# One softmax scaling moved from GpSimd to VectorE, a multiply moved behind three halvings, and the last expert's two products on one engine

## The chip, the cores and the metric

The kernel runs on all eight cores of one Trainium2 chip, four on each of its two dies. Each core works on 4 of the 32 images and no core waits for another. The metric is the device time in microseconds (us) of the slowest core. PE is TensorE, DVE is VectorE, ACT is ScalarE, POOL is GpSimd, and SP issues the transfers.

## The reference, cut to what matters

```python
# x: 32 images of 64 channels x 64 x 64; patches of 4 x 4 pixels give 256 tokens of 16 pixels
h = reduce_feats + aggre @ proj_w.T + proj_b         # attention of each token over its own 16 pixels
#   attn  = softmax over the 16 pixels of (q * scale) . k,  8 heads
#   aggre = sum over the 16 pixels of attn * v
y1 = mh_ssm(layernorm(h), forward weights)           # state space scan over 256 tokens, 8 heads, 16 states
y2 = mh_ssm(flip(layernorm(y1)), backward weights)   # the same, over the flipped tokens
h = h + flip(y2) + gelu(depthwise_conv(layernorm(h)))
# mixture of 16 experts, all computed, weighted by the renormalised two best of a softmax
h = h + sum_e dispatch[e] * ((silu(x @ w1[e]) * (x @ w2[e])) @ w3[e]),   x = layernorm(h)
```

## The kernel before, in words

A core holds its four images as two steps of two images. The two images of a step lie on the 128 partitions (64 channels each), and the 16 pixels of 256 tokens along the columns, 4096 columns in four chunks of 1024. Each engine has one list of work, written out by hand in the order in which it runs, and semaphores order the engines among each other. Nothing plans at run time: an instruction that waits holds up everything behind it in its engine's list.

**Attention.** For each step, TensorE projects values and keys, VectorE multiplies keys by queries, and TensorE sums to scores. VectorE scales the scores, takes their maximum and subtracts it (`centre_scores`, L506), ScalarE exponentiates, VectorE sums (`sum_exp`) and inverts the sum (`invert_den`, L516). GpSimd's `weigh_prob(s)` has two multiplies: of the exponentials by the pixels' inverse deviation into `gain` (L250), and of `gain` by the inverse sum (L253). ScalarE rounds the result to 16 bits (`prob_high`, L324), VectorE keeps the rounding's rest beside it (`split_prob`, L463), and TensorE spreads it over the channels (`spread_prob`). VectorE multiplies the values by it in four chunks (`weigh_v`, L471). The 16 pixels are then summed by halvings: the first one partly on GpSimd (`halve_early`, L258), the rest on VectorE (`halve_first`, L486), then three more (`halve_v`, L479). TensorE projects the sum (`finish`, L676), and VectorE adds it to `h` (`finish`, L493).

**The tower.** Four scan runs follow: forward for images of step one and two, backward for both. In the lists of the attention, calls of `tower_first(k)` put the beginning of run one between the pieces of step two; `tower_rest` holds all the rest. In a run there are 16 states in 8 pairs. For each pair, TensorE spreads the input over the states (`spread_dx`, L857 with three matmuls for each of the first four states, L861 behind them), VectorE multiplies it by B (`inject`, L1309), ScalarE makes the decays from what SP's transfers landed (L1138), VectorE scans (`scan`, L1317), GpSimd multiplies by C (L1254) and TensorE sums. `inject` of a pair needs that pair's `spread_dx`; a scan needs its `inject` and its decays. Between the first and the second pair of run one, VectorE has `scale(1)` (L1299): it finishes the layer norm of run two's input. It hangs on TensorE's centring (L816), ScalarE's square, TensorE's variance (L822) and ScalarE's logarithm and exponential (L1073). TensorE does the gate branch of run one (L832) before that centring, and the centring needs `finish(1)` of VectorE.

**The experts.** 16 experts for each of two halves of the tokens, so n goes from 0 to 31. TensorE makes both hidden products (L935), ScalarE applies silu to the first (L1167), GpSimd multiplies it by the dispatch weight (`weigh_act`, L1268), VectorE multiplies by the second (`gate_hidden`, L1406), and TensorE projects out (L943) into a bank in which it is summed. After the last one VectorE adds the sum to `h` (L1410), and SP writes it out.

Of the kernel before, what the change touches and what calls it, by code (L numbers as in the profile page):

```python
# [21 lines left out]
ALU = mybir.AluOpType  # L22
# [6 lines left out]
N = STRIDE * STRIDE  # L29
# [6 lines left out]
EXPERTS, HID = 16, 128  # L36
# [121 lines left out]
def attention_and_tower(core, xin, params, bsel, rsel, psel, weights, out):  # L158
# [52 lines left out]
    with nc.Block() as block:  # L211
# [17 lines left out]
        @block.gpsimd  # L229
        def _(pool):  # L230
            def mean(s, par):

                for c in range(KCH):
                    pool.wait_ge(S(f"x_in{s}_{c}"), 16)
                pool.wait_ge(S("rf_sum"), s)
                x = xt[par]
                pool.tensor_tensor(mean_t, x[:, 0:8 * T], x[:, 8 * T:16 * T], ALU.add).then_inc(S("mean_part"), 1)  # L237
                for i, n in enumerate((4, 2)):
                    pool.wait_ge(S("mean_part"), 3 * s + i - 2)
                    pool.tensor_tensor(mean_t[:, 0:n * T], mean_t[:, 0:n * T], mean_t[:, n * T:2 * n * T], ALU.add)\  # L240
                        .then_inc(S("mean_part"), 1)
                pool.wait_ge(S("mean_part"), 3 * s)
                pool.wait_ge(S("q_mm"), s)
                pool.wait_ge(S("h_base"), s)
                pool.tensor_tensor(rf, mean_t[:, 0:T], mean_t[:, T:2 * T], ALU.add).then_inc(S("rf_sum"), 1)

            def weigh_prob(s):

                pool.wait_ge(S("s_exp"), s + 1)
                pool.tensor_tensor(gain, prob[s], rstd[s], ALU.mult).then_inc(S("gain"), 1)  # L250
                pool.wait_ge(S("gain"), s + 1)
                pool.wait_ge(S("inv_den"), s + 1)
                pool.tensor_tensor(by_n(prob[s]), by_n(gain), bcast_n(rden, N), ALU.mult).then_inc(S("prob"), 1)  # L253

            def halve_early(s, c):
                pool.wait_ge(S("av"), KCH * s + c + 1)
                early = by_n(v[s])[:, :, c * TQ:(c + 1) * TQ]
                pool.tensor_tensor(early[:, 0:8], early[:, 0:8], early[:, 8:16], ALU.add).then_inc(S("av_half"), 1)  # L258

            mean(1, 1)  # L260
            weigh_prob(0)
            for c in range(EARLY_HALVES[0]):
                halve_early(0, c)
            weigh_prob(1)
            pool.wait_ge(S("h_out"), 1)
            pool.memset(by_seq(t.decay)[:, :, 0:1], 0.0).then_inc(tower_sem("starts"), 1)
            for c in range(EARLY_HALVES[1]):
                halve_early(1, c)
            tower_gpsimd(pool, core, t, tower_sem)
# [111 lines left out]
        def _(dve):  # L381
# [76 lines left out]
            def split_prob(s):  # L458

                dve.wait_ge(S("prob_hi"), s + 1)  # L460
                if s > 0:
                    dve.wait_ge(S("a_mm"), KCH * s)
                dve.scalar_tensor_tensor(prob16, hi, p("dup"), prob[s], ALU.mult, ALU.add).then_inc(S("prob16"), 1)  # L463
# [48 lines left out]
            def invert_den(s):  # L512
                dve.wait_ge(S("s_den"), s + 1)
                if s > 0:
                    dve.wait_ge(S("prob"), s)
                dve.reciprocal(rden, den).then_inc(S("inv_den"), 1)  # L516

            tower_first, tower_rest = tower_vector(dve, core, t, tower_sem)
            scale_weights()
            fold()  # L520
# [38 lines left out]
            tower_first(0)  # L559
            sum_exp(1)  # L560
            invert_den(1)
            split_prob(1)
            tower_first(1)
            weigh_v(1, 0)
# [3 lines left out]
            weigh_v(1, 3)  # L568
            tower_first(3)
            halve_first(1)  # L570
            tower_first(4)
            halve_v(1, 1)
            halve_v(1, 2)
            halve_v(1, 3)
            finish(1)
            tower_rest()

        @block.tensor
        def _(pe):
# [138 lines left out]
            spread_prob(1, 3)  # L718
            tower_first(6)
            finish(1)  # L720
            tower_rest()


# [69 lines left out]
def wide(view, n, w):  # L793

    at = n * WIDE % view.shape[-1]
    return view[:, at:at + w * WIDE]
# [6 lines left out]
def tower_tensor(pe, core, t, S):  # L803
# [143 lines left out]
    def first(k):  # L947

        if k == 0:
            centre(0)  # L950
        if k == 1:
            variance(0)
        if k == 2:
            project_in(0, "xi")
        if k == 3:
            project_xi(0, "dtp")
        if k == 4:
            project_xi(0, "b")
        if k == 5:
            project_xi(0, "c")  # L960
        if k == 6:
            spread_dx(0, 0)
            spread_dx(0, 1)

    def rest():
# [278 lines left out]
def tower_gpsimd(pool, core, t, S):  # L1244
# [25 lines left out]
    for r in range(4):  # L1270
        at = POOL_AT[r]
        for i, (k, w) in enumerate(PIECES):
# [7 lines left out]
                part_low(r + 1)  # L1280
            if i == at.get("conv"):
                add_conv()
    for n in range(2 * EXPERTS):
        weigh_act(n)


def tower_vector(dve, core, t, S):
# [113 lines left out]
    def gate_hidden(n):  # L1401
# [3 lines left out]
            dve.wait_ge(S("expert_mm"), n - HIDDENS + 1)  # L1405
        dve.tensor_tensor(t.hidden[n % HIDDENS], t.h2_bank[n % 4], t.act_h[n % ACTS], ALU.mult).then_inc(S("hidden"), 1)  # L1406

    def add_experts(j):
        dve.wait_ge(S("expert_mm"), EXPERTS * (j + 1))
        dve.tensor_tensor(half(h, j), t.y_bank[j][:, 0:T], half(h, j), ALU.add).then_inc(S("y_added"), 1)  # L1410
# [15 lines left out]
    def rest():  # L1426
# [36 lines left out]
                sum_dispatch(1)  # L1463
            gate_hidden(e)
        for e in range(EXPERTS):
            gate_hidden(EXPERTS + e)
            if e == LAG + 1:
                add_experts(0)
        add_experts(1)

    return first, rest
# [177 lines left out]
```

## Time and profile before

| what | us |
| --- | --- |
| median of three runs | 279.23 (277.54 to 285.47) |
| the profiled execution | 278.14 |
| its span, slowest core | 276.3 |
| its spans, all cores | 270.0 to 276.3 |
| busy: TensorE matmuls, VectorE, GpSimd, ScalarE | 209.7, 200.0, 156.4, 145.6 |
| the chain that ended last | TensorE 35%, VectorE 26%, issue 10%, GpSimd 8%, ScalarE 5% |

The span counts from the first to the last instruction of a core; the time of the execution has a little more around it. Busy times overlap, so they say which engine is loaded but not which one sets the end. For that one reads, stretch by stretch, which engine has no idle time, and what released the others.

### The profile page before, as it was taken

What the parts mean: (1) busy time and instruction counts of PE and PEld (TensorE: products, weight loads), DVE (VectorE), ACT (ScalarE), POOL (GpSimd) and SP (SyncE); (2) the same over time, 40 slices, a digit from 0 to 9 for tenths busy, and PEclk for the clock granted to TensorE, in tenths of its full rate; (3) what the DMA queues carried; (4) which work ended last, traced back from release to release, by engine and by line L of the source; (5) the groups of instructions that cost most, each with busy time, mean ns of one, the idle gap of its engine ahead of it and who ended that gap; (6) DMA issues with size and microseconds to landing.
All of it is one profiled execution on the core that took longest, in us unless ns stands there. A gap on an engine that the chain in (4) does not pass through costs nothing.

```text
span 276.3 us, 2682 instructions; the slowest of 8 cores (270.0 to 276.3 us)
## 1 busy us (share of the span) xinstructions
PE 209.7 (76%) x806; PEld 72.0 (26%) x810; DVE 200.0 (72%) x222; ACT 145.6 (53%) x224; POOL 156.4 (57%) x99
## 2 busy tenths in 40 slices
PE   0899989888466876579549884778069899999991
PEld 0534343224113421114102320113002233233320
DVE  0436597796486999999988999999997457444441
ACT  1374761168843697956963697445601185333330
POOL 0007433504140479977399639976368457777771
PEclk9999988999857999597957997597755999999999
DMA  6999200000059745897079924996004824554400
GB/s 120 305 289 317 114 0 0 1 0 4 35 155 223 174 106 151 154 246 163 26 175 203 233 68 108 212 238 147 0 5 132 249 78 156 157 168 164 141 0 20
DMA packets 12146, 36.18 MB, mean 131 GB/s; under 512 B 1348, under 2 KB 3684, under 8 KB 11876
## 3 DMA queue, kind: packets, MB, share of 16 engines
q1 hardware_dynamic: 12132, 36.01, 49.6%
q8 instruction: 6, 0.10, 0.2%
q14 instruction: 8, 0.07, 0.1%
HBM read 33.06 MB, written 1.38 MB: 125 GB/s over the span
## 4 chain that ended last, share of the span: by engine, by line
PE 35%; DVE 26%; issue 10%; POOL 8%; ACT 5%; POOLq 1%; DVEq 0%; ACTq 0%
PE psum L935 12%; DVE arena L1317 9%; PE psum L943 6%; DVE psum L1309 6%; PE psum L639 4%; POOL arena L1254 3%; PE psum L890 3%; PE psum L857 3%; DVE arena L471 2%; DVE arena L479 2%; PE psum L585 1%; PE psum L832 1%; ACT arena L1138 1%; PE psum L883 1%; POOL arena L1042 1%
## 5 line engine op out<-in xcount | busy, mean ns | idle before, releaser
L1254 POOL TENSOR_TENSOR arena<-arena 128x1024 f32<-128x1024 f32 (+1 forms) x36 | 75.6, 2116 | 35.2 <-DVE arena L1317 33.5
L1317 DVE TENSOR_TENSOR_SCAN arena<-arena,psum 128x1024 f32<-128x1024 f32 (+1 forms) x36 | 73.3, 2045 | 3.7 <-DVE psum L1309 1.6
L1138 ACT ACTIVATE arena<-arena,neg_a 128x510 f32<-128x510 f32 x64 | 41.8, 709 | 19.9 <-DMA arena<-dt_rows 19.5
L1268 POOL TENSOR_TENSOR arena<-arena 128x512 f32<-128x512 f32 x32 | 40.4, 1268 | 16.0 <-ACT arena L1167 16.0
L1309 DVE TENSOR_TENSOR psum<-psum,arena 128x1024 f32<-128x1024 f32 x32 | 38.7, 1211 | 3.2 <-PE psum L857 2.5
L1406 DVE TENSOR_TENSOR arena<-psum,arena 128x512 f32<-128x512 f32 x32 | 21.9, 689 | 25.0 <-POOL arena L1268 24.3
L935 PE MATMUL psum<-arena,w_raw 64*128 64x512 f32 x128 | 37.7, 670 | 0.0
L1167 ACT ACTIVATE arena<-psum 128x512 f32<-128x512 f32 x32 | 19.0, 597 | 34.8 <-PE psum L935 34.8
L890 PE MATMUL psum<-arena,pack 128*32 128x512 f32 x128 | 26.3, 799 | 8.8 <-POOL arena L1254 8.8
L861 PE MATMUL psum<-arena,rsel 96*128 96x512 bf16 x48 | 16.6, 431 | 17.1 <-DVE arena L1317 17.1
L857 PE MATMUL psum<-arena,psel 128*128 128x512 bf16 x44 | 15.2, 499 | 10.1 <-POOL arena L1050 4.1
L943 PE MATMUL psum<-arena,w 128*64 128x256 f32 x128 | 20.7, 404 | 1.4 <-DVE arena L1406 1.4
L639 PE MATMUL psum<-arena,wv_folded 128*128 128x512 f32 x32 | 18.2, 704 | 1.1 <-DMA arena<-in_xin 1.1
L237 POOL TENSOR_TENSOR arena<-arena 128x2048 f32<-128x2048 f32 x1 | 4.6, 4564 | 21.6 <-DMA arena<-in_xin 21.6
L639 PE MATMUL psum<-arena,wk_folded 128*128 128x512 f32 x32 | 16.6, 661 | 0.2 <-DVE arena L454 0.2
L250 POOL TENSOR_TENSOR arena<-arena 128x1024 f32<-128x1024 f32 x2 | 4.7, 2360 | 18.6 <-ACT arena L318 18.6
L840 PE MATMUL psum<-arena,pack 128*128 128x512 f32 x24 | 13.3, 657 | 2.1 <-ACT arena L1081 1.4
L935 PEld LDWEIGHTS psum<-arena,w_raw 64*128 64x128 f32 x128 | 10.2, 193 | 14.4 <-issue 13.4
L258 POOL TENSOR_TENSOR arena<-arena 128x512 f32<-128x512 f32 x5 | 6.7, 1349 | 12.1 <-DVE arena L471 12.0
L277 ACT ACTIVATE arena<-arena 128x1024 f32<-128x1024 f32 x8 | 8.4, 1051 | 9.1 <-DMA arena<-in_xin 7.8
L314 ACT ACTIVATE arena<-psum 128x1024 f32<-128x1024 f32 x8 | 8.1, 1016 | 9.6 <-PE psum L639 9.6
L943 PEld LDWEIGHTS psum<-arena,w 128*64 128x64 f32 x128 | 6.4, 134 | 24.5 <-DVE arena L1406 20.6
(166 smaller groups left out, 286.3 us busy)
## 6 DMA issues: line engine op xcount, KB each, us to landing
arena<-dt_rows SPq DMA_DIRECT2D x32, 512.0 KB, 7.4
arena<-d_rows SPq DMA_DIRECT2D x14, 512.0 KB, 3.7
arena<-in_xin SPq DMA_DIRECT2D x8, 512.0 KB, 12.1
arena<-arena SPq DMA_DIRECT2D x12, 128.0 KB, 5.3
pack<-in_params SPq DMA_DIRECT2D x1, 1178.0 KB, 17.8
w_raw<-in_wmoe SPq DMA_DIRECT2D x1, 1024.0 KB, 19.2
dt_rows<-arena SPq DMA_DIRECT2D x4, 256.0 KB, 2.0
arena<-d_rows SPq DMA_DIRECT2D x4, 256.0 KB, 4.1
```

What stands on the lines that cost most here:

```text
L639: mm = pe.matmul(dst[:, b * BANK:(b + 1) * BANK], weights, source[:, b * BANK:(b + 1) * BANK], start=True, stop=True)
L857: mm = pe.matmul(wide(t.dx_bank, n, 1), core.psel[:, 128 * k:128 * k + 128], t.parts[part], start=(part == 0), stop=(part == 2))
L890: mm = pe.matmul(t.y_bank[r % 2][32 * m:32 * m + 32, :], p("ysel", 32 * j, 32), wide(t.state, 4 * quad + m, 1), start=False, stop=(j == 3))
L935: pe.matmul(bank[n % len(bank)], core.w_raw[side, e * HID:(e + 1) * HID], t.tokens[j][side, :], start=True, stop=True) .then_inc(S(name), 1)
L943: mm = pe.matmul(t.y_bank[j][64 * q:64 * q + 64, 0:T], core.w3[:, 64 * e:64 * e + 64], t.hidden[n % HIDDENS][:, q * T:(q + 1) * T], start= ...
L1138: act.activation(by_seq(wide(t.decay, n, 1))[:, :, 1:T], by_seq(wide(t.landing, n, 1))[:, :, 1:T], ACT.Exp, scale=core.neg_a[:, at:at + 1] ...
L1167: act.activation(t.act_h[n % ACTS], t.h1_bank[n % 2], ACT.Silu).then_inc(S("h1_act"), 1)
L1254: pool.tensor_tensor(part, part, t.cm[r % 2].unsqueeze(1).to_broadcast([128, w, WIDE]), ALU.mult).then_inc(S("ch"), w)
L1268: pool.tensor_tensor(part, part, wide(t.landing, n, 1), ALU.mult).then_inc(S("act_d"), 1)
L1309: dve.tensor_tensor(pair, pair, t.bm[r % 2].unsqueeze(1).to_broadcast([128, 2, WIDE]), ALU.mult).then_inc(S("inject"), 2)
L1317: dve.tensor_tensor_scan(wide(t.state, n, w), wide(t.decay, n, w), wide(t.dx_bank, n, w), 0.0, ALU.mult, ALU.add)\
L1406: dve.tensor_tensor(t.hidden[n % HIDDENS], t.h2_bank[n % 4], t.act_h[n % ACTS], ALU.mult).then_inc(S("hidden"), 1)
```

## The change

`weigh_prob` on GpSimd is split in two. Its first multiply becomes `weigh_exp`; the second stays `weigh_prob`, on GpSimd for step one and on VectorE for step two, behind `invert_den(1)`. On VectorE `tower_first(4)`, which is run one's first `inject`, moves behind the three `halve_v` of step two. On TensorE the second pair of run one's spreads, `spread_dx(0, 1)`, moves from `tower_first(6)` into a new `tower_first(7)` behind `finish(1)`. Of the last expert (n = 31), GpSimd's multiply is dropped, and VectorE's `gate_last` does both: the second hidden product by the dispatch weight, then by silu's result.

```diff
@@ GpSimd
+            def weigh_exp(s):
+
+                pool.wait_ge(S("s_exp"), s + 1)
+                if s > 0:
+                    pool.wait_ge(S("prob"), s)
+                pool.tensor_tensor(gain, prob[s], rstd[s], ALU.mult).then_inc(S("gain"), 1)
+
             def weigh_prob(s):
 
-                pool.wait_ge(S("s_exp"), s + 1)
-                pool.tensor_tensor(gain, prob[s], rstd[s], ALU.mult).then_inc(S("gain"), 1)
                 pool.wait_ge(S("gain"), s + 1)
                 pool.wait_ge(S("inv_den"), s + 1)
                 pool.tensor_tensor(by_n(prob[s]), by_n(gain), bcast_n(rden, N), ALU.mult).then_inc(S("prob"), 1)
...
             mean(1, 1)
+            weigh_exp(0)
             weigh_prob(0)
             for c in range(EARLY_HALVES[0]):
                 halve_early(0, c)
-            weigh_prob(1)
+            weigh_exp(1)
             pool.wait_ge(S("h_out"), 1)
@@ VectorE
+            def weigh_prob(s):
+                dve.wait_ge(S("gain"), s + 1)
+                dve.wait_ge(S("inv_den"), s + 1)
+                dve.tensor_tensor(by_n(prob[s]), by_n(gain), bcast_n(rden, N), ALU.mult).then_inc(S("prob"), 1)
...
             invert_den(1)
+            weigh_prob(1)
             split_prob(1)
...
             halve_first(1)
-            tower_first(4)
             halve_v(1, 1)
             halve_v(1, 2)
             halve_v(1, 3)
+            tower_first(4)
             finish(1)
@@ TensorE
             finish(1)
+            tower_first(7)
             tower_rest()
...
         if k == 6:
             spread_dx(0, 0)
+        if k == 7:
             spread_dx(0, 1)
@@ GpSimd, experts
-    for n in range(2 * EXPERTS):
+    for n in range(2 * EXPERTS - 1):
         weigh_act(n)
@@ VectorE, experts
+    def gate_last():
+
+        n = 2 * EXPERTS - 1
+        part = t.hidden[n % HIDDENS]
+        dve.wait_ge(S(f"d_in{n // 2 % 4}"), 16 * (n // 8 + 1))
+        dve.wait_ge(S("h2_mm"), n + 1)
+        dve.wait_ge(S("expert_mm"), n - HIDDENS + 1)
+        dve.tensor_tensor(part, t.h2_bank[n % 4], wide(t.landing, n, 1), ALU.mult).then_inc(S("h2_d"), 1)
+        dve.wait_ge(S("h2_d"), 1)
+        dve.wait_ge(S("h1_act"), n + 1)
+        dve.tensor_tensor(part, part, t.act_h[n % ACTS], ALU.mult).then_inc(S("hidden"), 1)
...
         for e in range(EXPERTS):
-            gate_hidden(EXPERTS + e)
+            if e < EXPERTS - 1:
+                gate_hidden(EXPERTS + e)
             if e == LAG + 1:
                 add_experts(0)
+        gate_last()
         add_experts(1)
```

## Rows read from the trace of the kernel before

**Rows 1.** Span of core 0 with its mean granted TensorE clock.

```profile
core 0: 276.3 us, clock 0.875
```

**Rows 2.** VectorE's waits (total, times, longest), 90 to 235; its busy time, 94 to 210.

```profile
DVE psum L1309 <- PE psum L857: 0.7, 1, 0.7
DVE psum L1309 <- PE psum L861: 0.7, 1, 0.7
...
94.00:210.00 116.00, 109.18 (x90) 0.80 0.59 138
```

**Rows 3.** Timeline around scaling step two's probabilities: start, length, engine, line, [idle before <-releaser].

```profile
62.95 1.23 DVE L506 TENSOR_TENSOR arena<-arena 128x1024 f32<-128x1024 f32 x1
67.28 0.55 DVE L516 RECIPROCAL arena<-arena 128x64 f32<-128x64 f32 x1
67.98 2.35 POOL L253 TENSOR_TENSOR arena<-arena 128x1024 f32<-128x1024 f32 x1 [0.27 <-DVE arena L516]
68.20 1.28 ACT L1185 ACT_TABLE_LOAD   x1
70.36 1.06 ACT L324 ACTIVATE arena<-arena 128x1024 f16<-128x1024 f32 x1 [0.87 <-POOL arena L253]
71.44 1.28 DVE L463 SCALAR_TENSOR_TENSOR arena<-arena,pack 128x1024 f16<-128x1024 f16 x1 [3.61 <-ACT arena L324]
```

**Rows 4.** Timeline of core 0, from the first halving of step two to scale(1).

```profile
81.22 1.22 DVE L486 TENSOR_TENSOR arena<-arena 128x1024 f32<-128x1024 f32 x1
81.35 0.13 PEld L857 LDWEIGHTS psum<-arena,psel 128*128 128x128 bf16 x2 [3.10 <-DVE arena L1050]
84.23 1.23 DVE L1309 TENSOR_TENSOR psum<-psum,arena 128x1024 f32<-128x1024 f32 x1 [1.80 <-PE psum L857]
85.37 2.40 DVE L479 TENSOR_TENSOR arena<-arena 128x1024 f32<-128x1024 f32 x3
87.83 1.22 PE L676 MATMUL psum<-arena,pack 128*128 128x256 f32 x2 [2.39 <-DVE arena L479]
88.84 1.91 PE L832 MATMUL psum<-x_norm,pack 128*128 128x256 f32 x4
89.08 0.42 DVE L493 TENSOR_TENSOR h<-psum,h 128x256 f32<-128x256 f32 x1 [1.31 <-PE psum L676]
90.55 0.77 PE L816 MATMUL psum<-h,pack 128*128 128x256 f32 x2
93.39 0.42 DVE L1299 SCALAR_TENSOR_TENSOR x_norm<-psum,arena 128x256 f32<-128x256 f32 x1 [0.57 <-ACT arena L1073]
...
84.00:85.00 1.00, 1.00 (x6) 0.97 1.21 204
```

**Rows 5.** The same stretch on core 3 (timeline, and clock of one stretch), one row of core 1.

```profile
80.87 5.30 PE L857 MATMUL psum<-arena,psel 128*128 128x512 bf16 x12 [2.20 <-DVE arena L1050]
87.35 0.70 PE L676 MATMUL psum<-arena,pack 128*128 128x256 f32 x2 [1.17 <-DVE arena L479]
87.88 1.03 PE L832 MATMUL psum<-x_norm,pack 128*128 128x256 f32 x4
88.75 0.59 PE L816 MATMUL psum<-h,pack 128*128 128x256 f32 x2
90.97 0.42 ACT L1073 ACTIVATE arena<-arena 128x256 f32<-128x256 f32 x1
86.00:87.00 1.00, 0.17 (x1) 0.00 (x0) 0.93 (x3) 0.21 (x1) 0.00 (x0) 0.71 1.12 242
...
78.83 2.76 PE L857 MATMUL psum<-arena,psel 128*128 128x512 bf16 x12 [2.20 <-DVE arena L1050]
```

**Rows 6.** Timeline of the last two experts.

```profile
268.57 0.69 DVE L1406 TENSOR_TENSOR arena<-psum,arena 128x512 f32<-128x512 f32 x1 [0.95 <-POOL arena L1268]
268.86 1.27 POOL L1268 TENSOR_TENSOR arena<-arena 128x512 f32<-128x512 f32 x1 [0.37 <-ACT arena L1167]
270.22 0.69 DVE L1406 TENSOR_TENSOR arena<-psum,arena 128x512 f32<-128x512 f32 x1 [0.95 <-POOL arena L1268]
```

## The prediction

> **What bounds the kernel now.** I first read the spans of the cores. The time is that of the slowest core: core 0, which spans 276.3 us [rows 1]. The profiled execution took 278.14 us, 1.84 more than core 0's span. Then I read VectorE's waits from 90 to 235 us and its busy time from 94 to 210: it works 109.18 of 116.00 us, and its longest waits on TensorE inside the four scan runs are two of 0.7 [rows 2]. So from the second scan on VectorE sets the pace, and whatever starts that scan earlier moves everything behind it. Before it, the waits of VectorE add up to real time: 3.61 us ahead of splitting step two's probabilities, 1.80 ahead of run one's first multiply, 1.31 ahead of adding step two's projection, 0.57 ahead of scaling the normed input of run two [rows 3 to 5]. In the last expert stage TensorE is the bound; only the very last expert hangs on the chain ScalarE, GpSimd, VectorE, TensorE. So there are three places.
>
> **Place A, the scaling by the inverse sum.** GpSimd waits for VectorE's reciprocal, which starts at 67.28 and takes 0.55, and multiplies from 67.98 to 70.33 (2.35). ScalarE's rounding to 16 bits starts at 70.36. On VectorE the same shape, 1024 columns with a broadcast factor, is the centring of the scores, 1.23 us [rows 3]. It can start at 67.86 (its other input is GpSimd's first multiply, which had ended 0.27 before 67.98, at 67.71, so VectorE's queue does not wait for it) and ends at 69.09. ScalarE is not free then: its table load from 68.20 ends at 69.48. So the rounding starts at 69.50 instead of 70.36, **0.86 less**; of the 1.24 that the multiply saves, 0.38 is lost to the table load. What is late next is ScalarE itself: the rounding, four operations of run one's step size and the copy of the last value chunk follow each other there, and all move by 0.86. Nobody queued on VectorE behind the new multiply suffers, as VectorE waited there for 3.61 us. GpSimd's memset and its halvings come behind a shorter queue; the halvings wait for VectorE's products, which also come 0.86 earlier. SP's queue keeps its order: its transfers for run one hang on the step size and move by 0.86 too.
>
> **Place B, the order around run one's first multiply.** Now: VectorE halves at 81.22, waits until 84.23 for six spreading matmuls, multiplies, halves three times from 85.37 (2.40), and TensorE projects at 87.83 [rows 4]. New: the three halvings follow the first at once. With A, the first starts at 80.36. The halvings' input is VectorE's own, so they start at about 81.61 and end at 84.01, and TensorE projects at 84.07 instead of 87.83, 3.76 earlier. VectorE multiplies from 83.95 to 85.1 (the six spreads are done by then), and adds the projection at 85.1 instead of 89.08; the first scan follows. This is not yet the gain. The second scan stands behind the scaling of run two's input, and that behind TensorE: projection, now six spreading matmuls which used to be ahead of it, four matmuls of the gate branch, centring, ScalarE's square, variance, ScalarE's root. The cost of that chain is at one of two clocks, and I need both.
> At half clock (1.2 GHz, granted 0.50): 1.01 from projection to gate branch and 1.71 to the next free slot for the centring, which starts in effect at 90.55; from there 2.84 to the scaling at 93.39 [rows 4]. Six spreads are half of core 3's 5.30, so 2.65 [rows 5]. Sum 84.07 + 1.01 + 2.65 + 1.71 + 2.84 = 92.28, 1.11 less than 93.39.
> At full clock (2.4 GHz, granted 1.00): 87.35 to 87.88 is 0.53, then 0.87 to 88.75, then 2.67 to 0.03 after the root that ends at 91.39; six spreads are half of core 1's 2.76, so 1.38 [rows 5]. Sum 84.07 + 0.53 + 1.38 + 0.87 + 2.67 = 89.52, 3.87 less.
> Which clock? Core 0 began its spreads at 81.35 at half clock (its first record is missing, the weight load shows it [rows 4]) and was granted 0.97 in 84 to 85, so it rose some 2.7 us in. Core 3 began at 80.87 and was granted 0.71 in 86 to 87, so it rose at 86.6, 5.7 in [rows 5]. On core 0 the clock then fell again in the 2.39 us in which TensorE stood idle before the projection. The new order has spreads from 80.49, a pause of about 0.9, and then unbroken work, so I expect a rise as in those two rows. A rise as early as core 0's falls before the projection: 3.87. A rise 5.7 in, at 86.2, leaves the projection and 2.55 of the spreads at half clock: 86.99 when the spreads end, 90.53 at the scaling, 2.86 less. Middle for core 0: 3.4, A's 0.86 within it.
> The other cores gain less, because core 0 had the worst clock there. From first spread to scaling it took 12.04 us, core 3 10.86. The new order takes 9.03 to 10.04 by the two cases. For a core like 3 that is 0.8 to 1.8, plus 0.86: 2.2 in the middle. The time is that of a slowest core, which may be of either kind; I take 2.8.
> The Trainium skill, "TensorE: Matmul & The Clock Gate", Part 1 on the clock gate, says that the activity monitor runs on its own time and not from the kernel's start, so that the point of rise differs from run to run. Rows 5 agree, 2.7 us on one core and 5.7 on another; by that rule alone the sum is anything from the half clock's 1.11 to 3.87.
>
> **Place C, the last expert.** VectorE's product of the last but one starts at 268.57, so VectorE is free at 269.26. GpSimd's multiply of the last one runs from 268.86 to 270.13 and VectorE's own from 270.22 to 270.91 [rows 6]. New: two VectorE multiplies of 0.69 each, the first from about 269.26, the second behind it with a gap of 0.02 to 0.05, done at 270.67. ScalarE's result is there by 268.86, when GpSimd starts on it, and the matmul's is older. **0.25 less**, and the projection, the last sum and the output transfer follow as before. Two extra operands from SBUF cost nothing here that I can see, as GpSimd is idle.
>
> **The sum.** 2.8 + 0.25 = 3.0 us. Against the profiled execution: 278.14 - 3.0 = 275.1. The runs shown are 277.54, 279.23, 285.47 and the profiled 278.14; the one at 285.47 stands far out, and the mean of the other three is 278.3. Forecast 278.3 - 3.0 = **275.3 us**, which is 1.4% below the median of 279.23. A measurement of this kernel tells about 2% from no change, 5.6 us, so I call this within 2%.
>
> **Rivals.**
> *The clock stays low through the reordered chain* (slower than before). Removing the idle time does not make the clock rise in time; six spreads at half clock now stand between projection and scaling, where they used to run in a shadow. With half clock up to the scaling, centring and variance cost 0.5 more each (1.22 against 0.70 for such a pair [rows 4, 5]): 92.28 + 1.0 - 80.49 = 12.8 us from first spread to scaling, against core 3's 10.86. That is 1.9 lost, less 0.86 and 0.25: 0.8 slower, 279.1 us. It decides from where the rise is later than about 8 us after the first spread. For it: from 74 to 86.6 core 3 stayed at half clock through much work. Against it: rises 2.7 and 5.7 in.
> *VectorE becomes the bound already there.* If the chain on TensorE is shorter than summed, the scaling starts when VectorE is ready. Now it is ready at 93.39 - 0.57 = 92.82, 3.74 after it began to add the projection [rows 4]; so 85.10 + 3.74 = 88.84. That is 4.55 + 0.25 = 4.8 less, 273.5 us. Against it: even full clock gives 89.52.
> *Later waits take it back.* VectorE waits 0.7 twice on TensorE near 143 and 148 [rows 2]. If these hang on the clock and not on VectorE's own pace, up to 1.4 of 3.0 is lost: 276.7 us. Against: what releases them follows GpSimd's products of the scans.
> *Place A does nothing:* ScalarE or the copy of the value chunk behind it is late anyway. Then 2.1 are left: 276.2 us. The row of the table load speaks for 0.38 only.
>
> **How the numbers follow.** Forecast 0.55 (own range 274.0 to 276.5, the two rise cases on either kind of core and 0.3 to 0.5 us between executions); clock low 0.15; VectorE bound 0.05; taken back 0.15; A nothing 0.10. Leaving out no more than 2 in 10, the range is 273.0 to 278.6. The lower end takes in the VectorE bound, the upper end most of the case in which half the gain goes and runs are as spread as those shown, and a part of the low clock's. Faster by over 2% needs below 273.6: 0.07, all of the VectorE bound and a little of the forecast with lucky draws of the clock. Slower by over 2% needs over 284.8, which no case reaches by its mechanism: 0.03 for a median that catches executions like that of 285.47. Within 2%: 0.90.
>
> **What would show it.** A: ScalarE's rounding follows the table load within 0.05 us, VectorE's wait before the split is near 1.5 instead of 3.61 (3.61 less 1.23 and 0.86). B: no idle time of VectorE between the four halvings and the multiply, the projection 3.7 us after the first halving starts instead of 6.6, the adding of the projection 4.8 after it instead of 7.9, but 8.7 to 9.8 from the first halving to the scaling, with VectorE waiting about 0.5 to 2 us there on ScalarE's root. C: two VectorE multiplies back to back at the end. From the scaling to VectorE's last product it stays at 270.22 - 93.39 = 176.8 us, less C's share. The forecast is wrong if the clock is still half when the gate branch starts, or if those 176.8 us grow by a microsecond or more.

## The result, and the profile after

The changed kernel takes 275.99 us (median of 15 runs, 274.74 to 277.43), the kernel before 277.70 beside it. The ratio is 0.9929 with a 95% interval of 0.9909 to 0.9949: 2.0 us less, between 1.4 and 2.5. It is a gain, and one within 2%.

The slowest core of the profiled execution is core 2. Its timeline at place A answers to [rows 3] (start, length, engine, line, operation, and in brackets the idle time before and what ended it; VectorE's new multiply is L527):

```profile
67.14 0.55 DVE L522 RECIPROCAL arena<-arena 128x64 f32<-128x64 f32 x1
67.80 1.23 DVE L527 TENSOR_TENSOR arena<-arena 128x1024 f32<-128x1024 f32 x1
68.06 1.28 ACT L1199 ACT_TABLE_LOAD   x1
69.36 1.06 ACT L330 ACTIVATE arena<-arena 128x1024 f16<-128x1024 f32 x1
70.45 1.28 DVE L469 SCALAR_TENSOR_TENSOR arena<-arena,pack 128x1024 f16<-128x1024 f16 x1 [1.43 <-ACT arena L330]
```

The rounding stands right behind the table load, at 69.36, although its input is there at 69.03 (67.80 and 1.23). VectorE's wait before the split is 1.43 us instead of 3.61.

Place B on the same core, which answers to [rows 4]:

```profile
80.15 1.22 DVE L492 TENSOR_TENSOR arena<-arena 128x1024 f32<-128x1024 f32 x1
80.29 2.61 PE L870 MATMUL psum<-arena,psel 128*128 128x512 bf16 x6 [2.56 <-DVE arena L1064]
81.48 2.41 DVE L485 TENSOR_TENSOR arena<-arena 128x1024 f32<-128x1024 f32 x3
83.80 1.22 DVE L1323 TENSOR_TENSOR psum<-psum,arena 128x1024 f32<-128x1024 f32 x1
83.94 1.22 PE L688 MATMUL psum<-arena,pack 128*128 128x256 f32 x2 [1.04 <-DVE arena L485]
84.95 2.62 PE L870 MATMUL psum<-arena,psel 128*128 128x512 bf16 x6
85.20 0.43 DVE L499 TENSOR_TENSOR h<-psum,h 128x256 f32<-128x256 f32 x1 [0.17 <-PE psum L688]
87.41 1.03 PE L845 MATMUL psum<-x_norm,pack 128*128 128x256 f32 x4
90.94 0.42 DVE L1313 SCALAR_TENSOR_TENSOR x_norm<-psum,arena 128x256 f32<-128x256 f32 x1 [2.00 <-ACT arena L1087]
```

The four halvings and the multiply are now without a gap, TensorE projects 3.79 us after the first halving instead of 6.61, and the waits of 1.80 and 1.31 have become 0 and 0.17. In their place VectorE waits 2.00 us for ScalarE's root. Both groups of six spreads run at half clock here; the clock rises 7.0 us after the first of them began. Place C, which answers to [rows 6]:

```profile
265.41 0.69 DVE L1420 TENSOR_TENSOR arena<-psum,arena 128x512 f32<-128x512 f32 x1 [0.95 <-POOL arena L1282]
266.02 0.68 DVE L1429 TENSOR_TENSOR arena<-psum,arena 128x512 f32<-128x512 f32 x1
266.74 0.69 DVE L1432 TENSOR_TENSOR arena<-arena 128x512 f32<-128x512 f32 x1
...
268.18 0.42 DVE L1436 TENSOR_TENSOR h<-psum,h 128x256 f32<-128x256 f32 x1 [0.75 <-PE psum L956]
```

Two products of VectorE stand back to back, and the last one starts 1.33 us after the last but one expert's product instead of 1.65: 0.32 less.

To see where the time went I measured four stretches on every core of each profiled execution, from the timelines: from VectorE's reciprocal of step two to the first halving (A lies in it), from there to the scaling of run two's input (B), from there to the start of the last scan (no edit lies in it), and from there to the last sum (C). Means over eight cores, in us; the last column counts the cores whose TensorE clock was granted in full all the way from 31 to 33.5 us after the scaling, which the experiments will explain.

| kernel | to halving | to scaling | to last scan | to last sum | full at 31 |
| --- | --- | --- | --- | --- | --- |
| before | 13.93 | 11.15 | 115.72 | 61.32 | 5 of 8 |
| changed | 12.89 | 9.56 | 116.60 | 61.15 | 0 of 8 |

The two places ahead of the scans gave 1.04 and 1.59, the end 0.17. The stretch in which nothing was changed grew by 0.88. Together that is 1.9 less, close to the measured gain. The two are not the same thing: these are means over cores in one execution, and the time is that of the slowest core. One execution is a small sample, too; the changed kernel's profiled one, 274.74, was the fastest of its 15. But the spans of the eight cores, averaged over all executions except the few in which one die ran long at a lower clock, tell the same: 273.1 us before (25 executions, beside the experiments) and 271.3 changed (15), 1.8 less. So about a third of what the edited stretches gained was given back in the scan runs, and the experiments had to find out by what.

### The profile page after: what moved, and what is told of

It is laid out like the page before. It is cut to its first block, busy times and chain, and to the rows that moved or that the text cites. A ratio compares the mean times of both kernels' runs of the same rounds, so it can differ in the third digit from the quotient of the medians.

```text
span 272.6 us, 2687 instructions; the slowest of 8 cores (268.6 to 272.6 us)
## 1 busy us (share of the span) xinstructions
PE 209.7 (77%) x810; PEld 71.5 (26%) x810; DVE 202.0 (74%) x224; ACT 145.5 (53%) x224; POOL 153.0 (56%) x97
## 3 DMA queue, kind: packets, MB, share of 16 engines
HBM read 33.06 MB, written 1.38 MB: 126 GB/s over the span
## 4 chain that ended last, share of the span: by engine, by line
PE 33%; DVE 21%; issue 9%; ACT 8%; POOL 7%; DMA 6%; DVEq 0%; POOLq 0%; SPq 0%; ACTq 0%
PE psum L948 12%; PE psum L956 6%; DVE arena L1331 6%; DMA arena<-dt_rows 5%; PE psum L651 4%; DVE psum L1323 3%; POOL arena L1268 3%; PE psum L903 2%; DVE arena L477 2%; ACT arena L1152 2%; PE psum L870 2%; PE psum L845 2%; DVE arena L485 2%; POOL arena L1049 1%; PE psum L597 1%
## 5 line engine op out<-in xcount | busy, mean ns | idle before, releaser
L1282 POOL TENSOR_TENSOR arena<-arena 128x512 f32<-128x512 f32 x31 | 39.2, 1270 | 15.3 <-ACT arena L1181 15.0
L1420 DVE TENSOR_TENSOR arena<-psum,arena 128x512 f32<-128x512 f32 x31 | 21.1, 689 | 24.0 <-POOL arena L1282 22.3
L870 PE MATMUL psum<-arena,psel 128*128 128x512 bf16 x48 | 17.8, 530 | 8.9 <-POOL arena L1064 3.3
L853 PE MATMUL psum<-arena,pack 128*128 128x512 f32 x24 | 13.9, 685 | 1.4 <-ACT arena L1095 1.4
L263 POOL TENSOR_TENSOR arena<-arena 128x512 f32<-128x512 f32 x5 | 6.7, 1347 | 13.9 <-DVE arena L477 13.8
L948 PEld LDWEIGHTS psum<-arena,w_raw 64*128 64x128 f32 x128 | 10.2, 193 | 14.2 <-issue 13.2
L956 PEld LDWEIGHTS psum<-arena,w 128*64 128x64 f32 x128 | 6.4, 134 | 24.2 <-DVE arena L1420 19.9
```

The lines of the kernel that those rows point to most:

```text
L870: mm = pe.matmul(wide(t.dx_bank, n, 1), core.psel[:, 128 * k:128 * k + 128], t.parts[part], start=(part == 0), stop=(part == 2))
L948: pe.matmul(bank[n % len(bank)], core.w_raw[side, e * HID:(e + 1) * HID], t.tokens[j][side, :], start=True, stop=True) .then_inc(S(name), 1)
L956: mm = pe.matmul(t.y_bank[j][64 * q:64 * q + 64, 0:T], core.w3[:, 64 * e:64 * e + 64], t.hidden[n % HIDDENS][:, q * T:(q + 1) * T], start= ...
L1282: pool.tensor_tensor(part, part, wide(t.landing, n, 1), ALU.mult).then_inc(S("act_d"), 1)
```

## The experiments

**A alone, B alone, C alone, and the changed kernel again.** Each of the first three is the kernel before with one part of the diff shown above.

```diff
# A alone
+            weigh_exp(1)           # GpSimd, first product; the second on VectorE:
             invert_den(1)
+            weigh_prob(1)
             split_prob(1)
# B alone: VectorE's inject(0, 0) behind the halvings, TensorE's spread_dx(0, 1) behind finish(1)
# C alone: weigh_act(31) dropped, gate_last on VectorE
```

> The kernel before with place A alone: VectorE scales step two's probabilities. Theory 1 (the gain is ScalarE's earlier rounding and holds to the end): from VectorE's reciprocal to the first halving of step two 13.0 us on average over the cores instead of 13.93, from that halving to the scaling of run two's input 11.1 as before, time 0.9 us less than the kernel before, ratio 0.997. Rival (A matters only together with the new order, because the idle time ahead of run one's first multiply swallows it): halving to scaling grows by what A gives, time as before, ratio 1.000. For the steady part, from that scaling to the last scan: if its growth by 0.9 us in the changed kernel comes from the reordering, it is 115.7 here; if it comes from the draw of TensorE's clock, anything from 115 to 117.

Measured: ratio 0.9945 (0.9923 to 0.9967), 276.10 us.

> The kernel before with place B alone: three halvings ahead of run one's first multiply, second pair of spreads behind the projection. Theory 1: reciprocal to first halving 13.93 as before; halving to scaling 9.2 to 10.8, mean 9.6, instead of 11.15; the time is 1.6 us less less what the steady part gives back, ratio 0.994 to 0.997. Rival (TensorE's clock falls in the new pause between spreads and projection more often when A does not move the rest): halving to scaling 11.8 on several cores, ratio 1.000 or above. Steady part, scaling to last scan: if its growth to 116.6 is the work of the reordering, 116.6 here too and 115.7 with A alone; if it is the clock's draw, no such pattern.

Measured: ratio 1.0000 (0.9978 to 1.0022), 277.77 us.

> The kernel before with place C alone: both products of the last expert on VectorE. Theory 1: only the last microseconds differ: from the last but one product's start to the last sum's start 2.84 us instead of 3.09, time 0.25 us less, ratio 0.999, which is at the edge of what can be told. Rival (VectorE's second product waits longer for the first than 0.05 us, or the DMA-fed operand is late): no gain or a loss of up to 0.3 us. Its steady part is that of the kernel before, untouched by any edit ahead of it: a mean over the cores away from 115.7 by 0.5 or more would show how much the clock's draw alone moves it.

Measured: ratio 0.9999 (0.9973 to 1.0025), 277.59 us.

> The changed kernel once more, for a second trace. If the steady part from scaling to last scan is longer for a reason in the code, it is again 116.4 to 116.8 on average over the cores, and all cores wait 0.6 and 0.75 us on TensorE's spreads 50 and 54 us after the scaling. If the growth of 0.9 us was the clock's draw in one execution, it falls back towards 115.7 and some cores show neither wait. Ratio 0.993.

Measured: ratio 0.9918 (0.9890 to 0.9946), 275.12 us.

| kernel | to halving | to scaling | to last scan | to last sum | full at 31 |
| --- | --- | --- | --- | --- | --- |
| A alone | 12.99 | 11.77 | 115.86 | 61.33 | 6 of 8 |
| B alone | 13.89 | 11.06 | 116.71 | 61.59 | 0 of 8 |
| C alone | 13.89 | 11.17 | 115.78 | 60.95 | 7 of 8 |
| changed, again | 12.98 | 9.55 | 116.69 | 61.11 | 0 of 8 |

A alone shortens its stretch by the 0.9 us expected, and its time falls by 1.5. Its trace does not show the whole of that: the stretch to the scaling is 0.6 longer than before, as six cores have 11.9 to 12.2 us there where only one had before. So in this execution the rival, by which the wait behind swallows A, came true for the most part. The execution was the slowest of seven (276.85); over all seven the mean span of the cores is 1.0 us less than before (272.1), which is what the theory said. The 1.5 is that of the slowest cores.

B alone gives nothing. One trace shows both reasons. On five of its eight cores the rival came true that the clock stays low: 11.8 to 12.0 us from the first halving to the scaling. Core 5 of B alone:

```profile
82.50 1.22 DVE L486 TENSOR_TENSOR arena<-arena 128x1024 f32<-128x1024 f32 x1
86.30 1.22 PE L676 MATMUL psum<-arena,pack 128*128 128x256 f32 x2 [0.91 <-DVE arena L479]
87.31 2.77 PE L858 MATMUL psum<-arena,psel 128*128 128x512 bf16 x6
89.87 1.91 PE L833 MATMUL psum<-x_norm,pack 128*128 128x256 f32 x4
94.50 0.42 DVE L1301 SCALAR_TENSOR_TENSOR x_norm<-psum,arena 128x256 f32<-128x256 f32 x1 [3.08 <-ACT arena L1075]
```

Six spreads in 2.77 and four matmuls of the gate branch in 1.91 are the half clock's prices, and VectorE waits 3.08 us for the root: all that it gained by halving early. And the second reason is the scan runs, which are as long as in the changed kernel, 116.7. All three traces of the new order have it in the mean over their eight cores, 116.6 to 116.7; the three traces of the old order have 115.7 to 115.9. So the growth comes with B and is no accident of one execution. That C alone has 115.78 takes C out. C's own gain is on the timeline, 0.32 us, and too small for the measured time, whose interval reaches from 0.7 us faster to 0.7 slower.

**TensorE's old order, twice.** The changed kernel, with both pairs of spreads ahead of the projection as before.

```diff
             finish(1)
-            tower_first(7)
             tower_rest()
...
         if k == 6:
             spread_dx(0, 0)
-        if k == 7:
             spread_dx(0, 1)
```

> The changed kernel, but TensorE keeps both pairs of spreads ahead of the projection, as before. Theory 1 (TensorE's work from first spread to scaling is one chain, and the new order only takes an idle piece out of it): twelve spreads in 5.3 us at half clock end 5.4 after the first halving starts, the projection's sum is added at 6.2, VectorE is ready 3.74 later, so halving to scaling is 10.0 us instead of 9.55 in the changed kernel: 0.4 slower than it, ratio to the kernel before 0.993. Rival (moving the second pair of spreads is what made the gain): 11.0 as before, 1.4 slower than the changed kernel. Steady part from scaling to last scan: 116.6 in three traces of the new order, 115.7 to 115.9 in three of the old. If it is TensorE's order ahead of the scaling that shifts where its clock falls, 115.8 here, and the kernel ties or beats the changed one by up to 0.4 us; if it is VectorE's earlier halvings, 116.6.

Measured: ratio 0.9844 (0.9803 to 0.9886), 273.67 us.

> The changed kernel with TensorE's old order once more: VectorE's and GpSimd's edits, and no move of the second pair of spreads. Theory 2 (moving the spreads costs time: it leaves TensorE idle for about 1 us between spreads and projection, its clock then falls at another point of run one, 31 to 34 us after the scaling, which delays run two's step size by 1.2 us and makes VectorE wait 0.6 and 0.75 us on spreads 50 and 54 us after the scaling): again 0.984 to 0.987 to the kernel before, halving to scaling 8.7 to 8.9, scaling to last scan 115.5, and at most two or three of eight cores with those two waits. Rival (the first trace and timing were a lucky draw): 0.991, steady part 116.5, the waits on most cores.

Measured: ratio 0.9831 (0.9776 to 0.9885), 273.61 us. Both intervals lie below both of the changed kernel, and the mean of the two ratios is lower than its by 0.0086, which is 2.4 us. The mean span of the cores says the same, 269.1 and 268.6 against 271.3 of the changed kernel. The move of the spreads, which I had taken as part of the gain, costs about as much as the whole change was measured to gain. (What the second of these expectations calls run two's step size is that of the third run, run three in this text.)

| kernel | to halving | to scaling | to last scan | to last sum | full at 31 |
| --- | --- | --- | --- | --- | --- |
| old TensorE order | 12.97 | 8.82 | 115.50 | 60.98 | 6 of 8 |
| old TensorE order, again | 12.92 | 8.63 | 115.63 | 61.01 | 6 of 8 |

Core 0 of the first of them, around the scaling:

```profile
78.70 1.22 DVE L492 TENSOR_TENSOR arena<-arena 128x1024 f32<-128x1024 f32 x1
78.84 4.45 PE L869 MATMUL psum<-arena,psel 128*128 128x512 bf16 x12 [2.60 <-DVE arena L1062]
83.12 0.59 PE L688 MATMUL psum<-arena,pack 128*128 128x256 f32 x2
83.76 0.42 DVE L499 TENSOR_TENSOR h<-psum,h 128x256 f32<-128x256 f32 x1 [0.18 <-PE psum L688]
87.41 0.41 DVE L1311 SCALAR_TENSOR_TENSOR x_norm<-psum,arena 128x256 f32<-128x256 f32 x1
```

The four traces of the two kernels put 0.8 us of it ahead of the scaling and 1.1 in the scan runs. TensorE fills with spreads the time in which VectorE halves; they do not hold up the scaling there. Twelve take 4.45 us, not the 5.30 of [rows 5], because the clock rises among them; the projection is 0.7 us behind the halvings' end, at full clock, and the scaling has no wait at all: VectorE itself is the bound, 8.71 us after its first halving. My expectation of 10.0 put all twelve at half clock; that is what core 5 of this trace has, with 9.97, and the other seven have 8.4 to 8.7.

**What happens 31 us later.** The next two fences follow the same work on core 0 of the changed kernel (scaling at 86.94) and on core 0 of the old TensorE order (scaling at 87.41). First the changed one: the row with a colon is the 3 us from 31 us after the scaling, with TensorE's busy time and count, granted clock, DMA share and GB/s; then come the projections for run three's input, ScalarE's silu that waits for them, GpSimd's step size for that run, TensorE's sum over states of run two, the last of the three parts of run three's input that GpSimd makes, and two multiplies of VectorE, run two's last and run three's first.

```profile
117.94:120.94 3.00, 2.98 (x7) 0.64 1.04 254
...
120.79 2.59 PE L845 MATMUL psum<-x_norm,pack 128*128 128x256 f32 x8
122.55 0.69 ACT L1095 ACTIVATE arena<-psum,cols 128x512 f32<-128x512 f32 x1 [1.72 <-PE psum L845]
129.15 1.27 POOL L1049 TENSOR_TENSOR arena<-arena 128x512 f32<-128x512 f32 x1 [4.39 <-ACT arena L1120]
134.12 1.94 PE L903 MATMUL psum<-arena,pack 128*32 128x512 f32 x8 [4.06 <-POOL arena L1268]
137.45 1.16 POOL L1064 TENSOR_TENSOR arena<-arena 128x512 bf16<-128x512 f32 x1
137.13 1.23 DVE L1323 TENSOR_TENSOR psum<-psum,arena 128x1024 f32<-128x1024 f32 x1 [0.58 <-PE psum L874]
141.54 1.23 DVE L1323 TENSOR_TENSOR psum<-psum,arena 128x1024 f32<-128x1024 f32 x1 [0.74 <-PE psum L870]
```

```profile
118.41:121.41 3.00, 2.69 (x10) 1.00 0.98 225
...
120.36 1.99 PE L844 MATMUL psum<-x_norm,pack 128*128 128x256 f32 x8
121.53 0.69 ACT L1093 ACTIVATE arena<-psum,cols 128x512 f32<-128x512 f32 x1 [0.77 <-PE psum L844]
128.13 1.27 POOL L1047 TENSOR_TENSOR arena<-arena 128x512 f32<-128x512 f32 x1 [3.12 <-ACT arena L1118]
133.12 1.47 PE L902 MATMUL psum<-arena,pack 128*32 128x512 f32 x8 [2.80 <-POOL arena L1266]
136.44 1.16 POOL L1062 TENSOR_TENSOR arena<-arena 128x512 bf16<-128x512 f32 x1
136.73 1.21 DVE L1321 TENSOR_TENSOR psum<-psum,arena 128x1024 f32<-128x1024 f32 x1
140.54 1.23 DVE L1321 TENSOR_TENSOR psum<-psum,arena 128x1024 f32<-128x1024 f32 x1 [0.17 <-PE psum L869]
```

With the clock at 0.64 the projections start 33.85 us after the scaling, with 1.00 32.95. The silu is at 35.61 against 34.12, the step size at 42.21 against 40.72, the last part at 50.51 against 49.03, and VectorE waits 1.32 us against 0.17, for the spreads of run two's last pair and of run three's first. It is a delay of 1.5 us that passes through TensorE, ScalarE, GpSimd and TensorE and meets VectorE some 16 us after it arose. It reaches run three's first spreads by the three parts, and run two's last by the lists: GpSimd has a multiply by C behind the step size, TensorE's sum over states waits for that multiply (4.06 against 2.80 us) and starts 1.47 later, and the spreads of run two's last pair stand behind that sum. In ten traces, 80 cores, it is the same (of the traces below, those of the centring and of the doubling are not among them): on the 33 whose clock was full from 31 to 33.5 us the step size stood at 40.7 to 41.1 us, and VectorE's waits there were 0 to 0.17 us in sum; on the 47 others it stood at 41.5 to 43.6, and the waits were 0.7 to 1.6. The stretch from the scaling to the last scan is 115.3 us in the mean of the 33 and 116.7 in that of the 47. The two kinds stand side by side in one kernel: the kernel before has 115.2 on its five cores with full clock and 116.6 on the other three. So the growth of 0.88 is that of going from five cores of the fast kind to none: 5/8 of 1.4 is 0.9.

And when is it full? From windows of half a microsecond I read the clock's rises and falls on those 80 cores, relative to the scaling. There is a fall some 12 us ahead of that stretch. On all 33 it was 18.4 to 19.2 us after the scaling, and the last rise ahead of the scaling was 4.7 to 5.5 or 1.3 to 2.0 us before it. On 45 of the 47 it was at 17.2 to 18.4 or at 19.9 to 20.6, and on two at 18.7. The changed kernel's rises stood 5.5 to 6.4 or 3.6 us ahead of its scaling (3.7 on one) on all sixteen cores of its two traces, those of the old TensorE order at 4.7 to 5.5 on fourteen of sixteen, twelve of them with the full clock. At 5.0 to 5.5 a few cores of either kind meet, so it is the offset between the clock's steps and the work that goes with the outcome, not the order as such. That it causes it I have not shown apart from the work itself, as no experiment moved the clock alone.

**B on VectorE alone.** The kernel before with VectorE's move only.

```diff
             halve_first(1)
-            tower_first(4)
             halve_v(1, 1)
             halve_v(1, 2)
             halve_v(1, 3)
+            tower_first(4)
```

> The kernel before with one edit: VectorE's three halvings ahead of run one's first multiply, TensorE's order as before. Theory 2: place B is worth 2.3 us at the scaling (halving to scaling 8.8 instead of 11.15) and keeps it, steady part 115.5 to 115.9; ratio 0.990 to 0.993, where the same edit with TensorE's spreads moved gave 1.000. Rival (VectorE's earlier halvings are as bad without A, because only A puts the start where the clock rises in time): halving to scaling 11 to 12 on several cores and ratio 0.997 to 1.000.

Measured: ratio 0.9945 (0.9906 to 0.9983), 276.29 us. To scaling 9.36, to last scan 116.69, full at 31 on none of eight cores. Against B with TensorE's move, 1.0000, this is 1.5 us better, and the two intervals only just meet, so the move most likely costs without A too. But the stretch from the scaling to the last scan, the steady part of the expectations, did not stay at 115.7 as I expected (one core of 119.9 makes 0.5 of the 1.0): TensorE's old order by itself does not keep the clock full at 31 us when VectorE's halvings are moved. With A beside it, it did on twelve of sixteen cores. Here the rises stood at 3.8 to 4.0, 5.2 and 10.1 to 10.2 us ahead of the scaling.

**The pause filled.** The changed kernel, with six more matmuls on TensorE.

```diff
         if k == 6:
             spread_dx(0, 0)
+            for k in (2, 3):
+                for part in range(3):
+                    pe.matmul(wide(t.dx_bank, k, 1), core.psel[:, 128 * k:128 * k + 128], t.parts[part],
+                              start=(part == 0), stop=(part == 2))
```

> The changed kernel with its pause filled: the six matmuls of the second pair of spreads run ahead of the projection as in the old order, without telling anyone, and once more behind it, where the changed kernel has them. Only TensorE gets six matmuls more. If the unbroken work ahead of the projection is what moves the clock's later falls (theory 2), the steady part falls from 116.6 to 115.5 to 116.0 and the two waits of VectorE vanish on most cores; halving to scaling is then about 10.1, as the chain is six spreads longer at full clock (8.82 and 1.3). Ratio 0.990. Rival (it is where the spreads are counted and who waits for them, not the clock): steady part 116.6 with the two waits on nearly all cores, ratio 0.994 or more.

Measured: ratio 0.9900 (0.9856 to 0.9943), 275.04 us; to scaling 10.10, to last scan 116.16, full at 31 on three of eight cores. The mean to the scaling is the sum's, but by luck: the sum was for full clock, and the cores have 9.4 to 9.7 or 10.9 to 11.0. The steady part lies between the two, and on the three cores with full clock it is 114.8 to 115.5, with no such waits; the other five have them. So filling the pause moves the clock on some cores, and the part of my theory by which unbroken work alone decides falls. A kernel with six useless matmuls on its chain is not slower than the one without.

**The centring ahead of the second spreads.** The changed kernel with one more move.

```diff
-            tower_first(7)
...
         project_in(0, "z")
         centre(1)
+        first(7)
         variance(1)
```

> The changed kernel, with TensorE's second pair of spreads put behind the gate branch and the centring, ahead of the variance, so that it runs while ScalarE squares. Theory 1 (the chain from projection to scaling has two pauses of TensorE of about 0.5 and 0.8 us, and the spreads fit one of them): halving to scaling 8.6 to 8.9 us instead of 9.15 at full clock, and about 11.2 instead of 11.8 where the clock stays at half; 0.4 us faster than the changed kernel at the scaling, ratio to the kernel before 0.990 if the steady part stays at 116.6. Rival (run one's second multiply, which needs these spreads, becomes the late one): VectorE waits ahead of it by 0.5 to 2.5 us and halving to scaling is 9.5 or more, no gain.

Measured: ratio 0.9910 (0.9874 to 0.9946), 275.09 us. On five of eight cores the scaling comes 8.58 us after the first halving and without a wait, as expected, on two 11.24. To last scan it takes 117.68, a microsecond more than the changed kernel, and only one core has the full clock at 31. In this trace the scans lose again what the start wins. It shows them worse than they commonly are, since over all nine executions the cores' mean span is 270.4 us, 0.9 less than the changed kernel's; but the time, that of the slowest core, shows no gain that could be told from none.

**The doubled spreads.** Both kernels with each matmul that spreads a state beyond the fourth issued twice.

```diff
-            pe.matmul(wide(t.dx_bank, n, 1), ..., start=True, stop=True).then_inc(S("dx_mm"), 1)
+            for _ in range(2):
+                mm = pe.matmul(wide(t.dx_bank, n, 1), ..., start=True, stop=True)
+            mm.then_inc(S("dx_mm"), 1)
```

> The changed kernel with each matmul that spreads a state beyond the fourth of a run issued twice, same operands and same result, to keep TensorE busier in the scan runs. If the steady part is longer in the new order because TensorE's clock falls ahead of the first spreads of a run (VectorE waits 0.6 and 0.75 us on them 50 and 54 us after the scaling), the clock falls less often, those waits shrink below 0.3 us, and the steady part is 115.0 or less instead of 116.6. Rival (the waits hang on GpSimd's and ScalarE's parts, not on the clock): waits and steady part stay, 116.6 or more, as the added matmuls, 0.22 to 0.43 us each, fill idle time.

Measured: ratio 0.9932 (0.9897 to 0.9968), 276.03 us; to scaling 10.32, to last scan 116.77.

> The kernel before with the same doubling. If the clock is what sets the difference of the steady parts (115.8 old order, 116.6 new), both kernels have the same steady part with the doubling, 115.0 or less, and the changed kernel with doubling is faster than this one by the full gain ahead of the scaling, 0.95 for A, 1.6 for B and 0.2 at the end, 2.7 us. Rival (the order itself costs 0.9 later on): the difference of 0.9 stays with the doubling and the two kernels are 1.8 to 2.0 us apart.

Measured: ratio 0.9992 (0.9953 to 1.0032), 278.61 us; to scaling 11.30, to last scan 117.14.

This did not do what it was for. Neither kernel came near the 115.0, because on several cores the doubled matmuls ran at half clock themselves and held VectorE up:

```profile
138.89 1.89 PE L875 MATMUL psum<-arena,rsel 96*128 96x512 bf16 x4
...
140.89 1.23 DVE L1325 TENSOR_TENSOR psum<-psum,arena 128x1024 f32<-128x1024 f32 x1 [1.71 <-PE psum L875]
```

That is core 0 of the changed kernel with doubling, and both kernels have this wait of 1.7 on several cores. That the two steady parts are now close, 116.8 and 117.1, fits the view that the difference of 0.9 is not in the order as such; it proves nothing, since a new wait stands in the old one's place. The scaling, 10.32 against 9.56 with no edit ahead of it, shows how far the clock moves that stretch from one execution to the next.

## Why the prediction was right, and where it was not

The range and the sign held: 275.99 against 275.3 forecast, in 273.0 to 278.6. The gain was forecast as 3.0 us and is 2.0. That the time is missed by 0.7 only is in part luck: the forecast started from 278.3, and the kernel before takes 277.70.

*Place A*, 0.86. The mechanism is as told: reciprocal to rounding, table load as the second bound, wait of 1.43 where "near 1.5" was said. The stretch became 1.04 shorter in one trace, 0.95 in the other, as on some cores the spreading matmuls behind it met full clock. Measured alone it gave 1.5 us, with an interval of 0.9 to 2.1.

*Place B*, 2.0 beside A for the core that sets the time. The full clock's sum gave 9.15 us from first halving to scaling (89.52 less 80.36 is 9.16), and 12 of 16 cores of the two traces have 9.15. The late rise was taken as 5.7 us after the first spread, with 10.2; the other four cores have 10.7 to 10.8, their rise being 7.0 after it on core 2. So the chain was right and the clock's draw in it about right. The gain in that stretch was 1.59 on average. Of this little is left in the time: with B and C added to A the kernel is 0.6 us faster than with A alone (0.992 against 0.9945), which the intervals do not tell from nothing.

What this step missed: I costed the second pair of spreads on the chain, behind the projection, at 1.38 to 2.65 us, and never set against it the order that was there. With VectorE's halvings moved ahead, the twelve spreads lie beside them. The rival *VectorE becomes the bound already there* was given 0.05, because "even full clock gives 89.52", and that sum had the moved spreads in it. It is what happens when they are not moved: 88.84 less 80.36 is 8.5 us from the first halving to the scaling, and fifteen of sixteen cores have 8.4 to 8.7.

*Place C*, 0.25: 0.32 on the timeline.

*The step that failed* is "From the scaling to VectorE's last product it stays at 270.22 - 93.39 = 176.8 us". In the mean over the cores it grew from 175.6 to 176.3 with C's share in it, and by 0.88 to the last scan. On core 0, from whose rows I forecast, it did not: 176.8 before, 176.6 changed, and 175.8 on the slowest core of the changed kernel. Core 0 had both waits of [rows 2] already, and so had two other cores; the remaining five had next to none, 0.15 to 0.17, and in the changed kernel every core has one or both. I had taken one core's stretch for that of all, and so did not see that the others had something to lose. The rival "later waits take it back" named the two waits and priced them at up to 1.4. It came true with 0.9 in the mean, by cores that the rows did not show. What I held against it, that their releasers follow GpSimd's products of the scans, is true of the first wait only, and is no defence: the product itself stands behind run three's step size, which hangs on TensorE's clock some 15 us earlier. I had read the busy time of 109 in 116 us as a bound that shifts as one block. It does not, where some of its inputs come over a chain whose length changes with the clock.

The clause on the Trainium skill's page "TensorE: Matmul & The Clock Gate", Part 1, that the monitor runs on its own time, holds in these traces as far as they go: rises of the same kernel stood at different points of the work on different cores, in the changed kernel 5.5 to 6.4 us ahead of the scaling on twelve cores and 3.6 to 3.7 on four. (Of the two rises that the prediction sets beside it, the one 2.7 us in stands in [rows 4].) What I left out was to follow that rule past the stretch in which the order was changed.

## What to carry to other kernels

When a wait in front of work on one engine goes away, ask of every piece that was moved with it what it lay beside before: spreads that held nobody up beside VectorE's halvings cost 2.4 us once they stood behind the projection, 0.8 of it on the chain there and 1.1 in scan runs far behind, by the traces. Split such a change into its engines' parts and time each, because a kernel that is faster as a whole can hold a part that makes it slower; leaving out the move on TensorE gives 273.6 us, 1.6% below the kernel before. Read the stretch that is to stay as it is on every core, not on the slowest alone. And when a stretch with no edit changes its length, look at the granted clock some 15 us before the wait that grew.

## What the runs showed of the hardware that I had not expected

The clock's rises and falls, counted from one instruction of the work, do not spread evenly from core to core and run to run. They fall on a few offsets, and in these traces, one or two for each kernel, the offsets go with the kernel: 0 of 32 cores of the four traces with TensorE's new order, or with VectorE's move alone, had full clock 31 us after the scaling, against 18 of 24 of the kernels with the old order on both engines and 12 of 16 with A, VectorE's move and TensorE's old order. The two variants of the changed kernel stand between, three of eight with the pause filled and one of eight with the centring ahead. A likely reason is that the clock's rise itself sets when the scaling can come; that is argued, not shown.

The price of a wrong offset was 0.7 to 1.6 us on run three's step size on all but four of the 47 cores, 0.7 to 1.6 us of waiting on VectorE and 1.4 us in the mean from the scaling to the last scan. Where I followed it row by row, it came from half clock around one group of eight projections on TensorE.
